# Sums over a head's rows in the recurrent steps: one fp32 matmul replaced by two rounded matmuls over a high and a low part

**Profile.** How to read it: one execution, slowest core, us unless ns; L and a number is a source line. 1 busy time by engine, 2 the same in 40 slices (tenths; PEclk the granted TensorE clock), 3 DMA queues, 4 the chain that set the end, 5 groups by cost and what they waited for, 6 DMA issues and landing times.

```text
span 2063.4 us, 30981 instructions
## 1 busy us (share of the span) xinstructions
PE 1867.3 (90%) x10184; PEld 1407.4 (68%) x10184; DVE 1403.7 (68%) x3122; ACT 943.5 (46%) x2035; POOL 525.7 (25%) x948
## 2 busy tenths in 40 slices
PE   7888898988987897599999999996999999999969
PEld 4545455633543454488888988885888889888846
DVE  6566574048867676458887887875587878788740
ACT  2444454231223233345555555553455556555531
POOL 3000001002212121124343343422243433334210
PEclk9999999998999999699999999998899999999989
DMA  3000002020110011100000000000000000000010
GB/s 135 16 1 16 1 2 102 1 101 0 41 41 1 0 41 41 31 9 21 14 20 8 20 18 15 10 14 18 8 19 17 20 8 20 17 16 10 1 41 21
DMA packets 18506, 48.41 MB, mean 23 GB/s; under 512 B 2292, under 2 KB 8823, under 8 KB 16631
## 3 DMA queue, kind: packets, MB, share of 16 engines
q1 hardware_dynamic: 18424, 47.33, 6.9%
HBM read 46.21 MB, written 1.05 MB: 23 GB/s over the span
## 4 chain that ended last, share of the span: by engine, by line
PE 50%; DVE 6%; issue 3%; ACT 3%; DVEq 0%; ACTq 0%
PE psum L944 39%; PE psum L981 5%; PE psum L601 1%; PE psum L593 1%; ACT arena L1678 1%; DVE a_probs_low L1434 1%; DVE small L1383 1%; PE psum L1068 1%; PE psum L1045 1%; PE psum L901 0%; DVE x_by_token L1408 0%; DVE arena L1116 0%; PE psum L580 0%; PE psum L1046 0%; DVE small L1395 0%
## 5 line engine op out<-in xcount | busy, mean ns | idle before, releaser
L1772 POOL TENSOR_TENSOR arena<-arena,small 128x32 f32<-128x32 f32 x256 | 61.4, 240 | 708.8 <-DVE small L1395 708.8
L1678 ACT ACTIVATE arena<-psum,small 128x512 f32<-128x512 f32 x256 | 175.6, 686 | 135.9 <-DVE small L1389 132.4
L944 PE MATMUL psum<-a_probs_high,a_values_high 128*128 128x256 f32 x512 | 147.6, 288 | 36.0 <-issue 21.5
L1383 DVE TENSOR_REDUCE small<-psum 128x1 f32<-128x512 f32 x256 | 174.4, 681 | 3.7 <-PE psum L944 3.7
L1434 DVE TENSOR_TENSOR a_probs_low<-psum,a_probs_high 128x512 fp32r<-128x512 f32 x256 | 176.2, 689 | 1.0 <-ACT a_probs_high L1702 1.0
L1773 POOL TENSOR_SCALAR arena<-arena,small 128x480 f32<-128x480 f32 x256 | 170.9, 668 | 0.0
L1669 ACT ACTIVATE a_keys_high<-psum,arena 128x512 fp32r<-128x512 f32 x128 | 88.1, 688 | 163.8 <-PE psum L944 163.8
L1863 POOL TENSOR_TENSOR arena<-arena 128x512 f32<-128x512 f32 x64 | 80.2, 1253 | 300.8 <-DVE arena L1225 208.0
L981 PE MATMUL psum<-selections,arena 128*128 128x128 f32 x1024 | 154.4, 274 | 0.0
L1702 ACT ACTIVATE a_probs_high<-psum 128x512 fp32r<-128x512 f32 x256 | 151.5, 592 | 2.5 <-PE psum L981 0.7
L944 PE MATMUL psum<-a_value_weights_high,ctx_high 128*128 128x256 f32 x512 | 144.6, 282 | 0.4 <-DVE a_queries_low L1364 0.4
(11 more groups left out here) (251 smaller groups left out, 5046.1 us busy)
## 6 DMA issues: line engine op xcount, KB each, us to landing
arena<-in_wp SPq DMA_DIRECT2D x32, 257.0 KB, 2.6
arena<-in_w SPq DMA_DIRECT2D x4, 1024.0 KB, 5.9
ctx_by_channel<-in_wqt SPq DMA_DIRECT2D x2, 2048.0 KB, 11.2
ctx_by_channel<-in_wof SPq DMA_DIRECT2D x2, 2048.0 KB, 8.1
arena<-in_wo SPq DMA_DIRECT2D x32, 128.0 KB, 2.0
arena<-in_wv SPq DMA_DIRECT2D x16, 256.0 KB, 2.7
rwkv_weights<-in_rw SPq DMA_DIRECT2D x1, 3040.0 KB, 9.8
arena<-in_rw SPq DMA_DIRECT2D x1, 3040.0 KB, 9.9
```

Of the source, the lines that this page charges most:

```text
L944: ins = mm(out, x[u], y[v], start=k == 0 and j == 0, stop=k == len(lhsTs) - 1 and j == len(PARTS) - 1)
L1383: dve.tensor_reduce(small(0, n, p), PS[:, n % 2, :], AX.X, ALU.max).then_inc(a_mx, 1)
L1678: A(P3[:, n % 4, :], PS[:, n % 2, :], ACT.Exp, bias=small(1, n, p), scale=SCALE3, accum_out=small(2, n, p)).then_inc(a_exp, 1)
```

**Old kernel.**

- time, median of 3 runs: 2064.91 us (2062.64 to 2065.93)
- profiled execution: 2065.35 us, span 2063.4 us, granted TensorE clock 0.955 of full
- busy over the span: PE 90%, DVE 68%, ACT 46%, POOL 25%
- busy from 450 to 800 us (sum of seven 50 us windows): PE 312.2 us (89%), DVE 264.8 (76%), POOL 80.4 (23%), ACT 100.1 (29%)
- fp32 sums of the steps (L850), 440 to 840 us: 128 records, PE busy 70.34 us
- GpSimd product of a step (L1863): 64 times, mean 1253 ns
- scan of a step (L1225): 64 times, median 1229 ns, from 465.5 to 793.0 us

**Computes.**

```python
def step(s, rkvw):
    r_t, k_t, v_t, w_t = rkvw
    a = k_t[..., :, None] * v_t[..., None, :]
    out = jnp.einsum('bhi,bhij->bhj', r_t, u * a + s)
    s = a + w_t[..., :, None] * s
    return (s, out)
rkvw = tuple((jnp.moveaxis(t, 1, 0) for t in (r, k, v, w)))
_, out = jax.lax.scan(step, s0, rkvw)
...
m = og.mean(-1, keepdims=True)
va = ((og - m) ** 2).mean(-1, keepdims=True)
og = ((og - m) / jnp.sqrt(va + 1e-05)).reshape(b, l, e) * gn_w + gn_b
x1 = x + og * g @ Wo.T
```

**Modification.** The product of the states by r stays on GpSimd. ScalarE then copies it, rounded, into a high part; GpSimd subtracts that from the product for a low part; TensorE adds both with two float32r matmuls on a float32r view of the same selection matrices, which GpSimd rounds once at the start. The sum of step `it - 2` moves from the even place of step `it` to the odd one. The high part lies where the buffer Z is, the low part where the first mixed input is; the reads of the sums after the last step therefore wait for all 16 sums, where the first channel tile waited for 8. Two semaphores are merged, which changes counts.

```diff
-    REP_R = nc.alloc_sbuf_tensor_at("spread", ...)
+    REP_R, RED_R = (nc.alloc_sbuf_tensor_at(name, [P, S8 * P], F32R, offset=sel_at + 4 * k * S8 * P)...
+                    for k, name in enumerate(("spread", "reduce")))
...
 (TensorE, rwkv_reduce)
-                pe.wait_ge(r_rs[h], STEPS * r + it + 1)
-                mm(bank, RED[:, j, :], H.RS[it % 2], start=False, stop=j == S8 - 1).then_inc(r_red[h], 1)
+                pe.wait_ge(r_rsl[h], STEPS * r + it + 1)
+                mm(bank, RED_R[:, j, :], H.RSH[:, it % 2, :], start=False, stop=False)
+                mm(bank, RED_R[:, j, :], H.RSL[:, it % 2, :], start=False, stop=j == S8 - 1).then_inc(r_red[h], 1)
...
 (TensorE, rwkv_step)
-                if not odd and it > 1:
+                if odd and it > 1:
                     rwkv_reduce(r, h, it - 2)
                 if it == STEPS:
+                    rwkv_reduce(r, h, it - 2)
                     rwkv_reduce(r, h, it - 1)
...
 (ScalarE)
                 elif name == "g0":
                     for ct in range(CT):
-                        act.wait_ge(r_red[h], STEPS * r + 8 * ct + 8)
+                        act.wait_ge(r_red[h], STEPS * (r + 1))
...
+            def rwkv_step(r, h, place):
+                it, odd = divmod(place, 2)
+                if odd or it == 0:
+                    return
+                H, it = HALVES[h], it - 1
+                act.wait_ge(r_rs[h], STEPS * r + it + 1)
+                if it >= 2:
+                    act.wait_ge(r_red[h], STEPS * r + it - 1)
+                elif it == 0:
+                    act.wait_ge(r_unit[h], 11 * (r + 1))
+                A(H.RSH[:, it % 2, :], H.RS[it % 2], ACT.Copy).then_inc(r_rsh[h], 1)
...
 (GpSimd, rwkv_step)
                     if not odd:
+                        if it > 0:
+                            last = it - 1
+                            pool.wait_ge(r_rsh[h], STEPS * r + last + 1)
+                            pool.tensor_tensor(H.RSL[:, last % 2, :], H.RS[last % 2], H.RSH[:, last % 2, :].bitcast(F32), ALU.subtract)\
+                                .then_inc(r_rsl[h], 1)
                         return
...
                     if it >= 2:
-                        pool.wait_ge(r_red[h], STEPS * r + it - 1)
+                        pool.wait_ge(r_rsl[h], STEPS * r + it - 1)
...
+                pool.tensor_scalar(RED_R, RED, 1.0, 1.0, ALU.mult, ALU.mult)
                 pool.tensor_scalar(REP_R, REP, 1.0, 1.0, ALU.mult, ALU.mult).then_inc(r_sel, 1)
```

More of the change, by code:

```diff
@@ L180, in build @@
     REP, RED, ONES8, MEAN8, CENTER, IDENT = SEL[:, 0:8], SEL[:, 8:16], SEL[:, 16], SEL[:, 17], SEL[:, 18], SEL[:, 19]
-    REP_R = nc.alloc_sbuf_tensor_at("spread", [P, S8 * P], F32R, offset=sel_at)[:, :].rearrange("p (k m) -> p k m", k=S8)
+    REP_R, RED_R = (nc.alloc_sbuf_tensor_at(name, [P, S8 * P], F32R, offset=sel_at + 4 * k * S8 * P)[:, :].rearrange("p (k m) -> p k m", k=S8)
+                    for k, name in enumerate(("spread", "reduce")))
     crow_at = -(-nc.sbuf_base // 32) * 32
@@ L287, in __init__ @@
             self.XX = c1(CT * HN, "p (c n) -> p c n", c=CT)
+            at_z = c1.at
             self.Z = c1(2 * HN, "p (k n) -> p k n", k=2)
@@ L297, in __init__ @@
             self.RS = [self.XX[:, k, :] for k in range(2)]
+            self.RSH, self.RSL = (nc.alloc_sbuf_tensor_at(f"r_rs_{name}{h}", [P, 2 * HN], F32R, offset=arena_at + 4 * at)[:, :]
+                                  .rearrange("p (k n) -> p k n", k=2) for name, at in (("high", at_z), ("low", at_x5)))
             self.XH = self.XX.rearrange("p c n -> p (c n)").rearrange("p (i e) -> p i e", i=HT)
@@ L388, in build @@
     r_shift, r_z, r_zt, r_lora, r_tmp, r_x5 = per_half("shifted", "z", "ztanh", "lora", "mixtmp", "mixed")
-    r_unit, r_uev, r_rku, r_bn = per_half("unit", "unit_ev", "rku", "bonus_v")
-    r_rep, r_ae, r_se, r_rs, r_red = per_half("rep", "k_by_v", "state", "rstate", "red")
+    r_unit, r_uev, r_bn = per_half("unit", "unit_ev", "bonus_v")
+    r_rep, r_ae, r_se, r_rs, r_rsh, r_rsl, r_red = per_half("rep", "k_by_v", "state", "rstate", "rstate_high", "rstate_low", "red")
     r_sq, r_sum, r_rstd, r_y = per_half("sq", "head_sums", "rstd", "y")
@@ L776, in rwkv_z @@
                     pe.wait_ge(ld_rw[r], 16)
-                pe.wait_ge(r_shift[h], 6 * r + 2)
+                pe.wait_ge(r_shift[h], 8 * r + 2)
                 for k, (lo, hi) in enumerate(((0, 128), (128, 160))):
@@ L824, in rwkv_bonus @@
                 for ct in range(CT):
-                    pe.wait_ge(r_rku[h], 2 * r + ct + 1)
+                    pe.wait_ge(r_shift[h], 8 * r + ct + 3)
                     mm(half_bank(h, 2 + ct), ONES8, H.BON[:, ct, :], start=True, stop=True).then_inc(r_sum[h], 1)
@@ L896, in rwkv_part @@
                 elif name == "fk":
-                    pe.wait_ge(r_shift[h], 6 * r + 6)
+                    pe.wait_ge(r_shift[h], 8 * r + 8)
                     FKW = by_tile(r, "fk")
@@ L1283, in rwkv_part @@
                         dve.scalar_tensor_tensor(H.BON[:, ct, :], H.RC[:, ct, :], cv(v + "u", ct), H.KC[:, ct, :], ALU.mult, ALU.mult)\
-                           .then_inc(r_rku[h], 1)
+                           .then_inc(r_shift[h], 1)
                 elif name == "bon3":
@@ L1639, in rwkv_part @@
                         A(H.RR[:, i, :], half_bank(h, 2 + i % 2)[:, 0:E], ACT.Sigmoid).then_inc(r_act[h], 1)
+            def rwkv_step(r, h, place):
[9 more added lines that the diff above has]
+                A(H.RSH[:, it % 2, :], H.RS[it % 2], ACT.Copy).then_inc(r_rsh[h], 1)
             def rwkv():
-                for _, parts in PLACES:
+                for step, parts in PLACES:
+                    if step:
+                        rwkv_step(*step)
                     for part in parts:
@@ L1854, in rwkv_step @@
                     it, odd = divmod(place, 2)
+                    H, ct = HALVES[h], it // S8
                     if not odd:
+                        if it > 0:
[3 more added lines that the diff above has]
+                                .then_inc(r_rsl[h], 1)
                         return
-                    H, ct = HALVES[h], it // S8
                     if it == 0:
```

**Outcome.** The kernel now needs 2.4% more time.

2113.43 us median of 4 runs (2106.32 to 2121.95), against 2063.77 us (2061.98 to 2065.93) before: a ratio of 1.0239, 95% interval 1.0208 to 1.0269. The change costs about 50 us.

A forecast was written before the change was run, and what follows sets the result against it. The prediction took TensorE to bound most of the recurrent stretch, VectorE close behind. Terms -13 + 5 + 2 gave -6 us, so 2059 us, range 2045 to 2071.

The forecast's parts named there:

- -13 for TensorE: Recurrent stretch: two rounded matmuls replace the fp32 sum, freeing 18 to 26 us over 64 steps, of which 13 us count.
- +5 for VectorE: Recurrent stretch: another 80 us of GpSimd work lengthens VectorE's work, counted as 5 us of loss.
- +2 for the end: End of a phase: last sum waits for copy and subtraction, first channel tile's work moves behind it; about 2 us.
- VectorE's stretch: Recurrent stretch: VectorE subtractions overlapping GpSimd work take longer; may be some 15 us, of which 5 were counted.
- the strongest way to the slow side: GpSimd's doubled work slows VectorE's scans and mixes, VectorE sets the pace, about 2075 us; chance of slower 0.23.
- six tenths: Recurrent stretch: TensorE ends the waits perhaps six times in ten, leaving 11 to 16 us of its freed time.
- The price of the pair: Each step's sum: two rounded matmuls take 0.46 to 0.58 us instead of 0.86, freeing 0.28 to 0.40 us of TensorE.
- copies hidden, a later hand-over mostly hidden: Steps: 64 ScalarE copies of about 0.60 us find room; the sum's later place mostly hides the longer hand-over.

**Why the prediction was wrong.**

The prediction was 2059 us, a gain of 6 us made of -13 for TensorE, +5 for VectorE and +2 for the end; the kernel took 2113.43 us, 50 us longer than before.

The main cause of the loss is the 64 added GpSimd subtractions: VectorE's instructions that meet them take longer. The changed kernel with the subtraction left out took 2064.53 us, as long as before (ratio 0.9999); with the subtraction put back and used by nobody it took 2105.51 us, 41.0 us more. VectorE's busy time rose by 49.3 us between these two with the same instructions. Put alone into the kernel before, such a subtraction cost 28 us (2093.26), with VectorE busy 36.9 us more. In the changed kernel VectorE's operations that read a tensor from PSUM keep their length (684 ns before, 682 after), and many of those that read only SBUF are longer (a two-input operation 690 to 807, the copy of two columns 204 to 451, which alone makes 15.7 of VectorE's 42 us). Two kinds that read only SBUF are not longer: the scans of the steps (1397 before, 1376 after) and the batch norm's statistics (416 in both). The Trainium skill, SBUF — State Buffer, section "SBUF: two separate sides", calls the port pair that VectorE and GpSimd share an exclusive lock: a GpSimd instruction, or one of VectorE with two SBUF inputs or in a two-port mode, gets it for the whole instruction, and the other waits. The trace agrees, in both directions: a copy begun at 534.97 us ended at 536.03, with the GpSimd product that ended at 536.00, and a subtraction begun 0.04 us behind a scan took 2.25 us.

**The step that failed most: VectorE's stretch was taken as some 15 us, 5 of them counted.** The mechanism was named, as the strongest way to the slow side, but even there with a time of about 2075 us; in the sum the size was off by a factor of eight: 41 us instead of 5. A larger price stood in the trace of the kernel before. Two VectorE subtractions that met GpSimd for 0.78 us lost 0.62 us (1.93 against 1.31), which is 0.79 for each us of overlap; 64 subtractions of 1.27 us are 81 us, VectorE is busy 76% of that time, and 81 x 0.76 x 0.79 is 49 us. The measured stretch is 42 us against before, 49 us against the changed kernel without the subtraction, and 37 us with the subtraction alone in the kernel before. That the estimate comes this near is partly luck: it takes one pair's price for all of VectorE's work, and the scans and the readers of PSUM took no longer. The discount from 49 to 15 had no row behind it. Nor had the second, from 15 to 5: of 49.3 us of stretch 41.0 showed in the time, and of 36.9 us 28.

**The second: TensorE's freed time was counted at six tenths, 13 us, because TensorE was the busiest engine (89%).** The price of the pair was right (0.47 us from its start to the next matmul's instead of 0.86), but it bought nothing: with two rounded matmuls on the product alone (the low part left out), without copy and subtraction and at the old place, the kernel took 2062.52 us (ratio 0.9996, 0.9987 to 1.0006). From 455 to 800 us TensorE was then busy 296.3 us instead of 307.2, its granted clock was 0.88 instead of 0.93, and the steps came at nearly the old pace (323.9 us for 63 steps instead of 327.2). So being the busiest engine did not make TensorE's shorter work count; the six tenths had no row behind them. How much of the freed time went to waits and how much to the lower clock, no run separates.

**The third: copies hidden, a later hand-over mostly hidden.** The copies and the later place of the sum were free in the whole (2064.53 us with both, without the subtraction). The wait for the subtraction was not wholly hidden: TensorE stood 18.3 us before the sums' first matmul, against 7.2 us when it waited for the copy alone, and the time differs by 7.9 us (2113.43 against 2105.51), about as much as those runs can tell apart. At the end of the last phase about 2 us were forecast; copy, subtraction and sum stand in the chain from 852.10 to 854.90 us, and the chain from the last scan to the cross attentions grew by 4.4 us, from 51.7 to 56.1. Without the subtraction it was 53.9 us (789.9 to 843.79), so half of the growth comes with the copy and the order and half with the subtraction, some of it at a lower granted clock (0.76 in that stretch, 0.83 before).

TensorE's clock was lower too. The stretch of 455 to 800 us after (busy us and count of PE, PEld, DVE, ACT, POOL, then granted clock, DMA share, GB/s):

```profile
455.00:800.00 345.00, 274.43 (x792) 150.38 (x791) 262.92 (x385) 121.53 (x190) 140.90 (x112) 0.83 0.04 13
```

It is 0.83 of full, where it was 0.93 before. At the end of a phase TensorE waited 2.59 us for GpSimd, up to 545.75 us. The granted clock was 1.00 from 540 to 543 us, and from 545 us on it was at the lower of its two levels, 1.2 GHz (the number behind POOL's):

```profile
545.00:548.50 3.50, 2.75 (x7) 2.13 (x8) 1.36 (x2) 1.49 (x4) 0.70 (x1) 0.50 0.00 0
```

How much of the loss is the lower clock's, no run separates. With the rounded pair alone the clock was 0.88 and nothing was lost, but there TensorE had less to do. With the subtraction alone in the kernel before, TensorE's work was as before, the clock was 0.89, and 28 us were lost.

**What to carry to other kernels.**

An operation given to a GpSimd with idle time is not free where VectorE works from SBUF. Here 64 subtractions of 1.27 us, 81 us of GpSimd work, made VectorE 37 to 49 us busier, about half a us for each us, and three quarters or more of that showed in the time (28 of 37 us, 41 of 49). So look in the trace for what VectorE's instructions already lose where they meet GpSimd, and which of them lose nothing, and give a reason from the trace for any discount. Time freed on the busiest engine is worth something only if others wait for that engine at the instruction that gets shorter and are themselves short of time; here GpSimd, which had time, waited 92.8 us for the fp32 sums, ScalarE 12.0 us at the ends of the phases, and VectorE not at all. To split an operand into a high and a low part, look first for a way that reads one operand from PSUM, as VectorE's instructions of that kind kept their length here (no run tried it), or check that the fp32 operation is on the path at all.

**What the runs showed that was not expected.**

- A copy of 128 x 2 elements, about 0.15 us in the median, took up to 1.23 us beside GpSimd (64 of them: 13.1 us in sum before, 28.8 after, 9.5 without the subtraction).
- With less work TensorE was slower per matmul: with the rounded pair alone the granted clock from 455 to 800 us was 0.88 instead of 0.93, and a transpose of the norms took 413 ns in the mean instead of 325.
